# A projection's remainder taken straight from PSUM, 12 places for its parts, and both half stacks loaded behind its items

## The edit

In the FFN layers the copy to `full` is gone: VectorE computes (PSUM + bias) - first part in one instruction, and the PSUM bank is free when that is done. The buffers of the three parts grow from 6 places to 12; `rest` (and `full`, in the rotary layer alone) shrink from 6 slots to 4. Behind each of the items 4 to 15 SyncE now issues one piece, which is two loads: the first half of batch 0's stacks behind items 4 to 9, the second behind items 10 to 15. The attention's block no longer loads the second half. All but the last hunk lies in `project`, which the three layers share.

```diff
@@ -461,7 +461,8 @@
 
     nc = k.nc
     RING = 3
-    SLOTS = 6
+    SLOTS = 4
+    PLACES = 12
     TURNS = 3
     LAG = 2
     EARLY = 4
@@ -474,13 +475,14 @@
 
         ps = ctx.enter_context(nc.psum_tensor(f"{name}_ps", [P, RING, 2 if rope else 1, SEQ], F32))
         ps_v = ctx.enter_context(nc.psum_tensor(f"{name}_psv", [P, 2, SEQ], F32))
-        full = sb("full", [P, SLOTS, SEQ])
+        if rope:
+            full = sb("full", [P, SLOTS, SEQ])
         rest = sb("rest", [P, SLOTS, SEQ])
-        part = sb("part", [P, SLOTS, PARTS, SEQ], BF16)
+        part = sb("part", [P, PLACES, PARTS, SEQ], BF16)
         projected, taken, whole, first, less1, second, *third = map(sem, (
             "projected", "taken", "whole", "first", "less1", "second", "third0", "third1"))
         v_done, v_moved = map(sem, ("v_done", "v_moved"))
-        stored = [sem(f"stored{i}") for i in range(SLOTS)]
+        stored = [sem(f"stored{i}") for i in range(PLACES)]
         if rope:
             table = sb("table", [P, 2, SEQ])
             turn = sb("turn", [P, TURNS, 2, SEQ])
@@ -503,7 +505,7 @@
         def third_part(eng, n):
             eng.wait_ge(less1, n + 1)
             eng.wait_ge(second, n + 1)
-            eng.tensor_tensor(part[:, n % SLOTS, 2, :], rest[:, n % SLOTS], part[:, n % SLOTS, 1, :],
+            eng.tensor_tensor(part[:, n % PLACES, 2, :], rest[:, n % SLOTS], part[:, n % PLACES, 1, :],
                               ALU.subtract).then_inc(third[by_vector(n)], 1)
 
         @block.sync
@@ -516,12 +518,13 @@
             for n, (b, s) in enumerate(items):
                 when_split(sp, n)
                 sp.dma_start((k.q_dram, k.k_dram)[s][b].rearrange("i p t -> p i t"),
-                             part[:, n % SLOTS]).then_inc(stored[n % SLOTS], 16)
+                             part[:, n % PLACES]).then_inc(stored[n % PLACES], 16)
                 if n == EARLY:
                     sp.wait_ge(stored[0], 16)
                     sp.wait_ge(stored[1], 16)
-                if 0 <= n - EARLY < len(STACK_PIECES):
-                    load_piece(k, sp, 0, 0, 0, loads[0], STACK_PIECES[n - EARLY])
+                if n >= EARLY:
+                    half, piece = divmod(n - EARLY, len(STACK_PIECES))
+                    load_piece(k, sp, 0, 0, half, loads[half], STACK_PIECES[piece])
 
         @block.tensor
         def _(pe):
@@ -532,7 +535,7 @@
                 if when_moved and s == 0:
                     when_moved(pe, b)
                 if n >= RING:
-                    pe.wait_ge(taken, n - RING + 1)
+                    pe.wait_ge(taken if rope else less1, n - RING + 1)
                 if rope:
                     pe.matmul(ps[:, n % RING, 0], k.a_qk[:, 2 * s, :], x, start=True, stop=True)
                     pe.matmul(ps[:, n % RING, 1], k.a_qk[:, 2 * s + 1, :], x, start=True,
@@ -557,8 +560,8 @@
             return t.rearrange("p (t h d) -> p t h d", t=TPB, d=DH)
 
         def part_slot(eng, n):
-            if n >= SLOTS:
-                eng.wait_ge(stored[n % SLOTS], 16 * (n // SLOTS))
+            if n >= PLACES:
+                eng.wait_ge(stored[n % PLACES], 16 * (n // PLACES))
 
         @block.scalar
         def _(act):
@@ -566,7 +569,7 @@
                 when_loaded(act)
             def second_part(n):
                 act.wait_ge(less1, n + 1)
-                act.copy(part[:, n % SLOTS, 1, :], rest[:, n % SLOTS]).then_inc(second, 1)
+                act.copy(part[:, n % PLACES, 1, :], rest[:, n % SLOTS]).then_inc(second, 1)
 
             for n, (b, s) in enumerate(items):
                 part_slot(act, n)
@@ -574,19 +577,15 @@
                     if n >= LAG:
                         second_part(n - LAG)
                     act.wait_ge(whole, n + 1)
-                    act.copy(part[:, n % SLOTS, 0, :], full[:, n % SLOTS]).then_inc(first, 1)
+                    act.copy(part[:, n % PLACES, 0, :], full[:, n % SLOTS]).then_inc(first, 1)
                     if s == 1:
                         v_slot(act, b)
                         act.copy(k.v_sb[:, b, :, :, 0:DH], v_of(ps_v[:, b % 2])).then_inc(v_moved, 1)
                 else:
                     bias = k.b_qk[:, s:s + 1]
                     act.wait_ge(projected, n + 1)
-                    act.activation(part[:, n % SLOTS, 0, :], ps[:, n % RING, 0], ACT.Identity,
+                    act.activation(part[:, n % PLACES, 0, :], ps[:, n % RING, 0], ACT.Identity,
                                    bias=bias).then_inc(first, 1)
-                    if n >= SLOTS:
-                        act.wait_ge(less1, n - SLOTS + 1)
-                    act.activation(full[:, n % SLOTS], ps[:, n % RING, 0], ACT.Identity,
-                                   bias=bias).then_inc(taken, 1)
                     if n >= 1:
                         second_part(n - 1)
             for n in range(N - LAG if rope else N - 1, N):
@@ -599,14 +598,18 @@
             if rope:
                 dve.wait_ge(t_loaded, 64)
 
-            def less_first(n, dst):
-                return dve.tensor_tensor(dst, full[:, n % SLOTS], part[:, n % SLOTS, 0, :], ALU.subtract)
-
             def rests(n):
                 dve.wait_ge(first, n + 1)
                 if n >= SLOTS:
                     when_split(dve, n - SLOTS)
-                less_first(n, rest[:, n % SLOTS]).then_inc(less1, 1)
+                if rope:
+                    dve.tensor_tensor(rest[:, n % SLOTS], full[:, n % SLOTS], part[:, n % PLACES, 0, :],
+                                      ALU.subtract).then_inc(less1, 1)
+                else:
+                    dve.scalar_tensor_tensor(out=rest[:, n % SLOTS], in0=ps[:, n % RING, 0],
+                                             scalar=k.b_qk[:, n % 2:n % 2 + 1],
+                                             in1=part[:, n % PLACES, 0, :], op0=ALU.add,
+                                             op1=ALU.subtract).then_inc(less1, 1)
 
             for n, (b, s) in enumerate(items):
                 if rope:
@@ -621,7 +624,6 @@
                     if n > LAG and by_vector(n - LAG - 1):
                         third_part(dve, n - LAG - 1)
                 else:
-                    dve.wait_ge(taken, n + 1)
                     rests(n)
                     if s == 1:
                         v_slot(dve, b)
@@ -655,7 +657,7 @@
                         third_part(pool, n)
 
 
-    return [(st, 16 * len(range(i, N, SLOTS))) for i, st in enumerate(stored)]
+    return [(st, 16 * len(range(i, N, PLACES))) for i, st in enumerate(stored)]
 
 
 STACK_LOADS = 12
@@ -800,7 +802,6 @@
 
         @block.sync
         def _(sp):
-            load_stack(sp, 0, 1)
             for sem_, value in stores:
                 sp.wait_ge(sem_, value)
             for r in range(BATCH + 1):
```

## The program it belongs to

```python
# FFN layer                                   # rotary layer
qkv = xn @ Wqkv + bqkv                        q = rope(x @ W_q.T); k = rope(x @ W_k.T)
q, k, v = jnp.split(qkv, 3, axis=-1)          v = x @ W_v.T
scores = einsum('bqhd,bkhd->bhqk', q, k) / sqrt(dh)
attn = softmax(scores);  ctx = einsum('bhqk,bkhd->bqhd', attn, v)
```

## The kernel as it stood

| what | value |
|---|---|
| time, median of 3 runs | 1696.19 us (1692.82 to 1697.95) |
| profiled execution, its own time / its span | 1693.26 / 1691.5 us |
| busy share of the span: PE, DVE, ACT, POOL | 85%, 77%, 68%, 36% |
| projection, first FFN layer | 40.6 to 79.1 us; first store issued at 47.9 us |
| projection, rotary layer | 655 to 707 us |
| projection, second FFN layer | 1093 to 1133.5 us; first store issued at 1101.7 us |
| one store of an item | 384 KB, median 4.8 us (q) and 5.1 us (k) to landing in the FFN layers |
| one load of a stack piece | 96, 64 or 32 KB |

### Profiler output for the unedited kernel

How to read it: one execution, slowest core, us unless ns; L and a number is a source line. 1 busy time by engine, 2 the same in 40 slices (tenths; PEclk the granted TensorE clock), 3 DMA queues, 4 the chain that set the end, 5 groups by cost and what they waited for, 6 DMA issues and landing times. The chain is left out here.

```text
span 1691.5 us, 32458 instructions
## 1 busy us (share of the span) xinstructions
PE 1438.7 (85%) x12048; PEld 631.0 (37%) x12048; DVE 1302.4 (77%) x1948; ACT 1147.1 (68%) x1651; POOL 604.4 (36%) x913
## 2 busy tenths in 40 slices
PE   2679999999899947489999999358999999989993
PEld 1312222222768934112222223321222222377893
DVE  7499999997653237999999997759999999765322
ACT  5658898888343414368988896566888888743341
POOL 5532333332154534523333331262233333216353
PEclk9879999999699977779999999587999999969997
DMA  8511222211024731411212210051122221102475
GB/s 235 174 60 53 66 65 64 62 49 23 1 79 142 218 108 50 147 59 54 64 61 67 61 44 22 1 178 61 53 64 64 62 66 44 23 1 82 137 216 160
DMA packets 95544, 136.91 MB, mean 81 GB/s; under 512 B 22703, under 2 KB 71103, under 8 KB 94646
## 3 DMA queue, kind: packets, MB, share of 16 engines
q1 hardware_dynamic: 84266, 125.29, 24.3%
q0 software_dynamic: 11136, 9.72, 1.9%
HBM read 91.33 MB, written 44.19 MB: 80 GB/s over the span
## 5 line engine op out<-in xcount | busy, mean ns | idle before, releaser
L957 DVE TENSOR_REDUCE maxes<-f_att_ring 128x2 f32<-128x1024 f32 x512 | 605.5, 1219 | 25.8 <-PE f_att_ring L846 3.9
L1000 ACT ACTIVATE f_att_probs<-f_att_ring 128x1024 f32<-128x1024 f32 x512 | 518.3, 1025 | 60.3 <-PE f_att_ring L867 52.4
L886 PE MATMUL f_psl<-f_att_probs,v 128*9 128x256 f32 x4096 | 318.0, 383 | 3.5 <-DVE f_att_inverse L947 3.2
L957 DVE TENSOR_REDUCE maxes<-a_att_ring 128x2 f32<-128x1024 f32 x256 | 302.7, 1219 | 12.8 <-PE a_att_ring L846 1.8
L1000 ACT ACTIVATE a_att_probs<-a_att_ring 128x1024 f32<-128x1024 f32 x256 | 259.1, 1025 | 30.0 <-PE a_att_ring L867 26.1
L846 PE MATMUL f_att_ring<-k_stack,q_stack 48*128 48x512 bf16 x1024 | 206.7, 403 | 57.5 <-PEq L1518 23.4
L867 PE MATMUL f_att_ring<-q_stack,k_stack 51*128 51x512 bf16 x1024 | 201.9, 391 | 1.9 <-DVE maxes L957 1.9
L886 PE MATMUL a_att_ps_o<-a_att_probs,v 128*9 128x256 f32 x2048 | 158.9, 383 | 1.7 <-DVE a_att_inverse L947 1.6
L1333 ACT ACTIVATE f_moe_hidden<-f_moe_psh,f_moe_weights 128x256 f32<-128x256 f32 x184 | 76.6, 470 | 111.5 <-PE f_moe_psh L1280 110.7
L846 PE MATMUL a_att_ring<-k_stack,q_stack 48*128 48x512 bf16 x512 | 103.3, 403 | 31.2 <-PEq L468 14.2
L1490 POOL DMA_INDIRECT done_dram<-f_moe_rows_out,f_moe_row_token x92 | 90.4, 983 | 104.4 <-DVE f_moe_rows_out L1452 90.4
(11 more groups left out here) (201 smaller groups left out, 1875.8 us busy)
## 6 DMA issues: line engine op xcount, KB each, us to landing
f_moe_weights<-in_mlp SPq DMA_DIRECT2D x46, 578.0 KB, 3.9
q_stack<-q_dram SPq DMA_DIRECT2D x96, 96.0 KB
k_stack<-k_dram SPq DMA_DIRECT2D x96, 96.0 KB
q_dram<-f_proj_part SPq DMA_DIRECT2D x16, 384.0 KB, 4.8
k_dram<-f_proj_part SPq DMA_DIRECT2D x16, 384.0 KB, 5.1
q_stack<-q_dram SPq DMA_DIRECT2D x96, 64.0 KB
k_stack<-k_dram SPq DMA_DIRECT2D x96, 64.0 KB
sorted_dram<-zero SPq DMA_DIRECT2D x2, 2967.0 KB, 15.6
```

The costliest lines, as they stand in the source:

```text
L886: last = pe.matmul(ps_o[32 * g:32 * g + VW, j % 2, q], v_sb[:, b, kt, 4 * j + g, :], probs[:, (8 * j + 2 * kt + g // 2) % PROBS, g % 2, q] ...
L957: dve.tensor_reduce(by_pair[:, quarter, :, c], ring_slot("queries", r * UNITS + w), AX.X, ALU.max).then_inc(q_maxed, 1)
L1000: act.activation(probs[:, v % PROBS], ring_slot("keys", b * UNITS + v), ACT.Exp, scale=SCALE).then_inc(exp_done, 1)
```

## Measured

The edit cost 0.76% of the run time.

| | before | after |
|---|---|---|
| median time | 1695.26 us (4 runs) | 1707.86 us (4 runs, 1707.03 to 1709.52) |
| ratio, 95% interval | | 1.0076 (1.0061 to 1.0090) |
| span of the profiled execution | 1691.5 us | 1706.0 us |
| first FFN layer: last splitting pass ends / attention starts | 78.7 / 79.5 us | 66.5 / 83.0 us |
| rotary layer: attention starts | 707.8 us | 715.4 us |

The account below looks back on a forecast made before the run. After the copy's removal, SyncE's last transfer issue, held by DMA at 237 GB/s, was to end the FFN projections. Terms -3.5 - 3.5 + 2.5 = -4.5 us gave 1691.8 us, 8 in 10 between 1687 and 1697.

Parts of the forecast that it names:

- its own sum of -4.5 us: Whole kernel: -3.5 and -3.5 us for the two FFN layers, +2.5 us for the rotary layer.
- the DMA as one pipe: First FFN projection's end: some 7.0 MB moved at 237 GB/s before SyncE's last issue, at 74 to 77 us.
- the arithmetic: FFN projections: without ScalarE's copy and with 12 places, first layer's arithmetic ends near 67 us instead of 78.7.
- the rotary layer: Rotary projection's end: a pair of loads before and behind the last store adds about 2 us before the attention.
- The other side: Extra 0.79 MB in the queue: FFN projections end 1 to 2 us later, plus rotary 2 us: 1702 us; slower 0.09.

## Afterwards

### Why the prediction was wrong

It forecast 1691.8 us (its own sum of -4.5 us from 1696.19 gives 1691.7), with 1687 to 1697 as its range; 1707.86 was measured.

- **Main cause.** The loads of the second half of batch 0's stacks (the copies of q and k in which the attention finds its operands, read back from DRAM), moved from the attention's start to places behind items 10 to 15 of the projection, held the last issue of SyncE, which issues all these transfers, and with it the start of each attention. With these loads put back to the attention's start, the rest of the change made the kernel 15 us faster than before (1681.7 against 1696.78, ratio 0.9924); moved alone they made it 17 us slower (1713.84, ratio 1.0102). They cost so much because the stack loads use few of the 16 DMA engines: between store bursts of about 350 GB/s, with 16 or 17 packets in flight, the queue ran at 45 to 90 GB/s and a share of 0.1 to 0.2, with 2 or 3 packets in flight. The same bytes as extra stores delayed the first attention by 2.1 us, as loads by 10.1. Cut into loads of one slot (8 rows each instead of up to 24), the same loads gave back 6.6 us of the total, with 7 to 9 packets in flight between the bursts, and brought the landing of a store from 7.9 to 3.4 us.
- **The step that failed: the DMA as one pipe.** The forecast let all bytes of the projection share one rate, 237 GB/s, and so SyncE's last issue come at 74 to 77 us in the first layer. It came at 82.2. By that rule the 0.79 MB of the moved half cost 3.3 us; they cost 10.1. Nor was the rate that of a steady backlog: in the stretch it was read from (55 to 62 us before the change), six of 40 slices have a share under 0.1, where next to nothing moved, and the rest holds bursts beside slices at about 100 GB/s. In the next stretch, 62 to 70 us, with loads between the stores throughout, the same trace gave 213 GB/s, and the changed kernel 164 (70 to 80 us). The share of 0.71 beside the mean was the sign: a queue with a backlog and idle engines is not short of bandwidth, but unevenly filled. The Trainium skill says how, in "DMA: Bandwidth & Descriptors", section "Why a DMA increments its semaphore by 16 and not by 1": a transfer issued by SyncE runs on the largest number of engines up to 16 that divides the slowest dimension of both its sides, and on the lowest-numbered ones. By that rule a load repeated for three slots would run on 3 engines, for two on 2, a single slot of 8 rows on 8, and a store of 128 rows on 16. The traces agree: shares of 0.1 to 0.2 and 2 or 3 packets in flight with loads of three and two slots, shares of mostly 0.4 to 0.7 and 7 to 9 packets with single slots, 16 or 17 packets with stores. Which of the 16 engines carried a load is not shown by any run here.
- **Right: the arithmetic.** Without ScalarE's copy to `full` TensorE set the pace, 2.61 us for two items, and the last item was split at 66.5 us, where the forecast had 67 (78.7 before). VectorE's instruction for the remainder grew from 692 to 749 ns, and TensorE kept that pace all the same. The 15 us of the kernel without the moved loads are what was left of this gain, together with that of the 12 places for the parts instead of 6; in the changed kernel it became 16 us of idle waiting for SyncE.
- **Right: the rotary layer.** Loads behind the last items were forecast at about 2 us there, 2.5 in the sum. From the start of its first bf16 pass to the start of its attention the layer took 49.7 us before (658.1 to 707.8) and 51.7 after (663.7 to 715.4).
- **The other side was named and priced too low.** The forecast's way to slower, the queue held by the extra bytes, had the FFN projections end 1 to 2 us late and 1702 us in total. The starts came 3.5 and about 3.1 us later than the layers before them account for, and the attentions themselves took 2.6, 2.5 and 1.5 us longer.
- **Missing: the attention's own length.** It took 337.8 to 338.1 us in some cases and 339.6 to 340.7 in others; the longer ones go with a slower return of TensorE's clock and a second fall of it, as told below. The forecast moved each attention as a block of fixed length, so 6.6 of the 14.5 us between the two spans had no term in the sum. What makes one attention fall into the longer kind is not settled.

### What to carry to other kernels

A mean DMA rate under a backlog is not a capacity: look at the busy share in fine slices, and if the queue is late while the share is low, count engines per transfer, since here a narrow load delayed the wide stores that stood behind it and in the end the engine that issues them. Cut or shape loads so that they spread over the engines, or put them where nothing waits behind them. And before moving an issue ahead of a block's end, ask whether that issuing engine is the one whose last instruction opens the next block.

### What the runs showed of the hardware beside that

TensorE's clock fell while it waited between projection and attention, and returned only well inside the attention. In the first layer (columns as above, the clock is the last but two):

```profile
91.50:106.00 14.50, 8.86 (x39) 1.67 (x37) 13.53 (x13) 5.73 (x7) 5.41 (x11) 0.50 0.22 79
106.00:108.00 2.00, 2.00 (x16) 0.26 (x12) 1.29 (x2) 1.08 (x2) 0.00 (x0) 0.50 0.13 53
108.20:112.00 3.80, 3.77 (x43) 1.05 (x39) 3.50 (x4) 3.02 (x3) 0.22 (x1) 1.00 0.15 56
```

```profile
95.00:112.60 17.60, 11.96 (x55) 2.04 (x53) 15.45 (x14) 7.00 (x9) 5.40 (x11) 0.50 0.20 71
112.60:114.50 1.90, 1.90 (x14) 0.26 (x12) 1.23 (x1) 0.98 (x2) 0.22 (x1) 0.50 0.16 58
114.70:118.00 3.30, 3.30 (x37) 0.89 (x35) 3.18 (x3) 3.04 (x5) 0.66 (x2) 1.00 0.02 6
```

The first is of the kernel before, the second after the change: half speed (1.2 of 2.4 GHz) up to 108.1 us, 28.5 us after the attention's first matmul, and up to 114.6, 31.5 us after it. In each attention of the longer kind the clock fell once more, for a few us near the end, and in none of the shorter kind. The first layer again, before and then after the change, the same place in the attention's tail:

```profile
405.00:408.40 3.40, 3.06 (x38) 0.79 (x38) 1.24 (x3) 2.46 (x4) 0.00 (x0) 1.00 0.08 14
```

```profile
411.00:414.40 3.40, 3.40 (x29) 0.52 (x21) 0.00 (x0) 2.91 (x3) 0.00 (x0) 0.58 0.07 14
```

Of the 18 attentions in the six traces the 12 with such a fall took 339.6 to 340.7 us and the 6 without one 337.8 to 338.1. In the 6 the full clock had come back 28.3 to 28.8 us after the first matmul, in the 12 after 28.9 to 31.5 us, so the length goes with how long the half speed lasted at the start; which of the two costs how much, and why it lasted longer, is not shown. With the moved loads put back, the first two attentions were of the short kind and the third of the long, though all three started earlier than before the change, so a later start is not needed for it. Shortly ahead of the fall after the change TensorE had been busy for 1.02 us of 2.00 (409 to 411 us). Before the change it was busy for only 0.75 us of 2.00 (403 to 405 us) at nearly the same place, and the clock stayed at full speed, so such a gap alone does not bring the fall about; its cause is open.
